# Packed experts of the second layer: an index beyond the last row for padding slots, and a bound on the gather

**Trace summary.** How to read it: one execution, slowest core, us unless ns; L and a number is a source line. 1 busy time by engine, 2 the same in 40 slices (tenths; PEclk the granted TensorE clock), 3 DMA queues, 4 the chain that set the end, 5 groups by cost and what they waited for, 6 DMA issues and landing times.

```text
span 2267.6 us, 37753 instructions
## 1 busy us (share of the span) xinstructions
PE 1624.3 (72%) x11926; PEld 1177.3 (52%) x11926; DVE 1585.2 (70%) x4925; ACT 1113.0 (49%) x3308; POOL 1076.7 (47%) x1384
## 2 busy tenths in 40 slices
PE   4878888875266866866756966734576889999955
PEld 3444566662045655655645745632343367767742
DVE  6777655435688888888887683245576578888667
ACT  2543344435867777776863332311343256666610
POOL 4433212005274674674565437767621066776711
PEclk7977879995555555555555688965797889999967
DMA  4111000002000000000000102322211000000000
GB/s 134 47 42 42 25 24 18 24 23 93 14 8 8 12 11 8 9 12 10 1 1 1 53 19 80 109 83 66 58 40 72 11 4 1 2 2 1 2 1 19
DMA packets 67302, 67.51 MB, mean 30 GB/s; under 512 B 9955, under 2 KB 58966, under 8 KB 66566
## 3 DMA queue, kind: packets, MB, share of 16 engines
q1 hardware_dynamic: 58930, 53.09, 7.2%
q0 software_dynamic: 5120, 10.50, 1.8%
q10 hardware_dynamic: 3040, 1.38, 0.3%
HBM read 30.41 MB, written 8.39 MB: 17 GB/s over the span
## 4 chain that ended last, share of the span: by engine, by line
DVE 32%; PE 27%; POOL 15%; ACT 9%; issue 9%; SPq 5%; DMA 2%; ACTq 1%; DVEq 0%; POOLq 0%
DVE weights L2956 5%; SPq L660 4%; POOL weights L1116 4%; PE bank L1510 3%; ACT rope_c L3963 3%; ACT rope_s L3963 3%; PE bank L1526 3%; PE bank L1974 2%; PE bank L1695 2%; DVE small L2997 2%; POOL weights L1124 2%; POOL hid L1091 2%; DVE feat_o L3009 2%; DVE nmax L2574 2%; PE bank L1372 2%
## 5 line engine op out<-in xcount | busy, mean ns | idle before, releaser
L1695 PE MATMUL bank<-V,probsT 128*128 128x9 f32 x1024 | 234.0, 362 | 79.3 <-ACT probsT L3974 79.3
L1695 PEld LDWEIGHTS bank<-V,probsT 128*128 128x128 f32 x1024 | 224.1, 325 | 116.3 <-ACT probsT L3974 97.5
L2574 DVE TENSOR_REDUCE nmax<-bank 128x4 f32<-128x1024 f32 x144 | 176.1, 1223 | 66.2 <-PE bank L1299 59.1
L3974 ACT ACTIVATE probsT<-bank 128x512 f32<-128x512 f32 x128 | 76.0, 597 | 176.3 <-PE bank L1682 173.9
L4115 ACT ACTIVATE big<-bank,nmax 128x256 f32<-128x256 f32 x256 | 119.7, 485 | 51.9 <-DVE nmax L3497 51.8
L860 POOL TENSOR_TENSOR big<-big,rinv 128x512 f32<-128x512 f32 x128 | 132.5, 1049 | 19.2 <-DVE rinv L3503 19.2
L3805 ACT ACTIVATE feat_o<-bank 128x1024 f32<-128x1024 f32 x72 | 73.7, 1024 | 118.2 <-PE bank L1299 90.2
L3805 ACT ACTIVATE O<-bank 128x1024 f32<-128x1024 f32 x72 | 73.8, 1024 | 106.4 <-PE bank L1299 79.0
L1116 POOL DMA_INDIRECT weights<-h_rows,V x96 | 91.7, 955 | 51.2 <-issue 29.0
L2883 DVE TENSOR_REDUCE nmax<-bank 128x2 f32<-128x512 f32 x128 | 85.6, 684 | 41.8 <-PE bank L1669 41.3
L1669 PE MATMUL bank<-qT 48*128 48x256 bf16 x256 | 70.3, 403 | 43.8 <-ACT weights L3917 33.3
(11 more groups left out here) (756 smaller groups left out, 5251.2 us busy)
## 6 DMA issues: line engine op xcount, KB each, us to landing
qT<-parts SPq DMA_DIRECT2D x276, 32.0 KB
big<-V SPq DMA_DIRECT2D x192, 32.0 KB
y_rows<-weights SPq DMA_DIRECT2D x24, 256.0 KB, 2.3
big<-parts SPq DMA_DIRECT2D x180, 32.0 KB
weights<-in_weights_l_ffn SPq DMA_DIRECT2D x1, 4832.0 KB, 15.8
weights<-in_weights_l_attn SPq DMA_DIRECT2D x1, 3904.0 KB, 12.0
qT<-V SPq DMA_DIRECT2D x96, 32.0 KB
weights<-in_weights_l_ffn SPq DMA_DIRECT2D x1, 2860.0 KB, 12.7
```

Of the source, the lines that this page charges most:

```text
L1695: last = mm(pb[1][:, t * S + h * wide:t * S + (h + 1) * wide], probsT[:, h % 2, at:at + P], values_of(b, k)[:, h * wide:(h + 1) * wide], s ...
L2574: V_.tensor_reduce(to, scored.rearrange("p (i a n) -> p i a n", i=HPG, n=n), AX.X, ALU.max, negate=True).then_inc(score_max.sem, 1)
```

**Old kernel.**

- time before, median of 3 runs: 2269.66 us (2266.65 to 2275.89)
- the profiled execution, its own time: 2269.32 us
- its span in the profile: 2267.6 us
- busy in the span: PE / DVE / ACT / POOL: 72% / 70% / 49% / 47%
- gathers from h_rows (L1116): 96, first begins at 1359.5 us, last at 1479.2 us
- a gather's landing after issue, min / median / max: 2.3 / 2.5 / 3.0 us
- gathers from y_rows (L1124): 64
- software DMA queue: 5,120 packets, 10.50 MB, 1.8% of the 16 DMA engines' span

**Reference program.**

```python
# B, T, D = 8, 256, 128; E, H = 32, 128; TOPK = 4
h = _layernorm(x) * (1 + cb) + sb
scores = softmax(h @ router_w.T + router_bias)
picked = the TOPK largest scores of a token, divided by their sum
for e in range(32):
    y_e = (silu(h @ gate_w[e].T) * (h @ up_w[e].T)) @ down_w[e].T
routed = sum over e of weight(token, e) * y_e
shared = (silu(h @ sgate_w.T) * (h @ sup_w.T)) @ sdown_w.T
x = x + gb * (routed + shared)
```

**Change tried.** A padding slot's index was the number of its own partition (0 to 127), so that a gather fetched 128 rows always. Now it is 2 x 2048 - 1 = 4095. The gather gets a bound of 2047, with which an index above it is left out and is no error; the row of the buffer keeps what it held. The number of gathers, their buffers, their semaphores and what is computed from the tiles are as before.

```diff
@@ gather_tiles @@
                     nc.gpsimd.indirect_dma_start(gathered[i % RING1][:, t, :], None, h_rows,
-                                                 bass.IndirectOffsetOnAxis(ap=token_of[:, at:at + 1], axis=0)).then_inc(gather_in[i % RING1], 16)
+                                                 bass.IndirectOffsetOnAxis(ap=token_of[:, at:at + 1], axis=0),
+                                                 bounds_check=B * S - 1, oob_is_err=False).then_inc(gather_in[i % RING1], 16)
@@ l1_slots @@
                 empty = spare1(0, TILES1)
-                wide_step_of(V_.tensor_scalar(empty, pb[6][:, 0:TILES1], 0.0, lane, ALU.is_equal, ALU.mult))
+                wide_step_of(V_.tensor_scalar(empty, pb[6][:, 0:TILES1], 0.0, float(2 * B * S), ALU.is_equal, ALU.mult))
                 wide_settle()
                 V_.scalar_tensor_tensor(token_of, pb[6][:, 0:TILES1], -1.0, empty, ALU.add, ALU.add).then_inc(asked.sem, 1)
```

**After the run.** Run time stayed within half a per cent, up by 0.20%.

| | median us | lowest to highest | runs |
|---|---|---|---|
| before | 2272.51 | 2265.5 to 2281.94 | 31 |
| changed | 2277.21 | 2271.79 to 2282.3 | 31 |

The ratio of the times is 1.0020, with a 95% interval of 1.0013 to 1.0028: the changed kernel is slower, by 0.2%, some 4.5 us (0.002 x 2272.5). The two profiled executions took 2269.32 us before and 2275.91 us after; a single pair is as far apart as that by chance alone, and the medians are the measure.

The account below looks back on a forecast made before the run. The prediction took GpSimd's issue of 96 gathers, 1.25 us each, to set the stage's pace. Its sum was 2269.7 + 4 (bound) - 1 (last landing) = 2273 us, with a range of 2248 to 2298 us.

Parts of the forecast that it names:

- the likeliest case: Gathers from h_rows: GpSimd still handles all 128 indices and the bound adds 30 to 50 ns; 2273 us, within 0.5%, chance 0.42.
- a small loss as the sign: Whole kernel: 4 us more and about 1 us less give 2273 us against 2269.7 us; slower by over 0.5%, chance 0.34.
- 1 us less at the last landing: End of the gather stage: only the last landing, 2.32 us, is waited for; at most 2 us, about 1 us less.
- GpSimd's issue as the limit: Gather stage: one gather costs 1.25 us, 96 cost 120 us; 5.0 us of issue for a group against TensorE's 3.8 us.
- The rival that was named: Gathers on GpSimd: two thirds of 0.95 us goes by rows fetched; saves 20 us, 2250 us; faster by over 0.5%, chance 0.24.
- The term that was mis-sized: Each gather on GpSimd: a compare or register for the bound adds 30 to 50 ns; 96 x 0.04 = 4 us more.
- The other costly case: Gathers on GpSimd: the bound sends each index through slower code, 0.25 us for a gather, 2294 us; slower by over 0.5%, chance 0.34.

**Why the prediction was right.**

- **The outcome.** The forecast was 2273 us with a range of 2248 to 2298 us, a change within 0.5% as the likeliest case (0.42), and a small loss as the sign: 4 us more for the bound, 1 us less at the last landing. Measured were 2277.21 us, 0.20% (0.13 to 0.28%) above the kernel before, some 4.5 us. Of the 4.2 us between forecast and time, 2.8 us are the starting point: the forecast began from 2269.7 us, the median of three runs, and 31 runs of the kernel before gave 2272.51 us. The range of 50 us is over ten times the effect, so that the number alone says little; it is the account of the stage that the runs bear out.

- **The main cause.** GpSimd takes some 52 ns more for an indirect DMA with a bound (lowest 992 against 940 ns, median 997 against 944 ns), and in this stage it issues 96 of them one after another. 96 x 0.052 = 5.0 us, and the stretch from the first to the last gather grew by 4.87 us (119.70 to 124.57 us). With the bound alone, the padding slots carrying their old indices and no row skipped, the gathers took the same 997 ns and the kernel, at 2276.32 us, was slower by 0.16% (0.05 to 0.26%). With the bound put on the 64 later gathers from y_rows as well, these went from 945 to 998 ns.

- **What paces the stage.** The prediction read GpSimd's issue as the limit, from gathers every 1.25 us with no wait between them, 5.0 us for a group of four, against 3.8 us of TensorE work for it. That held. TensorE waits for gathers 23 times in the changed kernel, 44.8 us in all (38.1 us before), and nothing in the stage absorbed the added time: it is 4.49 us longer up to the first gather of the next stage.

- **What the saved traffic is worth.** The prediction gave the third of the rows that is no longer fetched (2.1 MB) no more than the last landing, about 1 us. It was less: that landing went from 2.32 to 2.10 us, 0.22 us, and it took 2.10 us as well with no row fetched at all. (The landing of the last store was 0.16 us shorter too, but over the runs it lay between 2.01 and 2.68 us without regard to the rows fetched, and is not counted.) The DMA engines' share in the second half of the stage fell from 0.34 to 0.25, and the stage did not get shorter for it.

- **The rival that was named.** A gather whose time goes by the rows really fetched would have saved 20 us and ended at 2250 us. With all indices beyond the bound, so that no row was fetched, a gather took 997 ns, the same as with all 128 rows fetched, and the kernel 2276.52 us. The part of it that a skipped row gives back is zero. The Trainium skill ("DMA: Bandwidth & Descriptors", SWDGE vs HWDGE vs iDMA) says that for a DMA issued from GpSimd a software on that engine computes the descriptors, one pair for each DMA operation. The trace agrees that the work is GpSimd's, which a gather without a bound occupies for 0.94 us; that fewer rows would mean a shorter gather doesn't follow, as the run without any fetch shows.

- **The term that was mis-sized.** The price of the bound was put at 30 to 50 ns, with 0.04 us in the sum (4 us), as a compare or a register for the bound. It is 52 ns, 5.0 us. No row of the kernel before gave that price, and the forecast said so: that a guess came this close is luck. The other costly case that it named, 0.25 us for a gather, is nearly five times what was measured. And it isn't the register move: the 96 moves of 29 ns that the bound brings run while the gather before them is still at work, and with the bound held in one register for all gathers the stretch of the gathers was 124.66 us and the kernel as slow (2276.45 us, by 0.18%, 0.05 to 0.30%). The time is inside the gather's instruction. With 0.052 us for the bound and 0.22 us back from the last gather's landing, the sum would have been 4.8 us. The trace has 4.49 us up to the next kind of gather in the changed kernel, and 4.8 to 5.3 us in the four other kernels that have the bound.

- **What stays open.** Why a bound costs GpSimd 52 ns inside the instruction can't be seen in a trace, nor whether that price, or the 0.94 us, depends on the number of indices: every gather here has 128. Each bounded gather was also told that an index beyond the bound is no error (oob_is_err=False), so the price belongs to the two settings together; neither was run alone.

**What to carry to other kernels.**

Ask what paces a gather before making it fetch less. Here the price was one for each indirect DMA on GpSimd, 0.94 us and 0.30 us between two, and rows left out were worth 0.2 us in all, with the DMA engines a third busy. What would follow, but was not tried, is that this stage needs fewer gathers and not emptier ones. A bound is not free either: 52 ns for each gather, which counted here because the gathers are issued back to back and waited for. Where speed is all that it is for, leave it off gathers whose indices are always inside.

**What the runs showed of the hardware.**

- A bounded gather of 128 rows takes GpSimd 992/997 ns (min/median) with none, a third and all of the indices beyond the bound (12,288 in 96 gathers). An index beyond the bound neither costs nor saves time there.
- A skipped row does not take its packets away. The software queue had 5,120 packets with 10.50, 8.42 and 4.25 MB; what changed is their size. Packets under 512 bytes, over all queues, were 9,955 with all rows fetched, 10,389 with a third skipped and 11,491 with none fetched; the last is 1,536 more than the first, 16 for each of the 96 gathers. And the gather's semaphore still got its 16 counts, for which TensorE's turn of a group waits: the landing of a gather that fetches nothing still took 2.1 us (median), against 2.5 us with all rows.
